# Sort stage of a graph network on one core: the next step's key one-hots move to the middle of a step, and TensorE counts late records before the next keys

## The chip, the cores and the metric

One core of a Trainium2 chip runs the whole program. The metric is the device time of one execution in microseconds (us): 16866.47 us, the median of three (16853.83 to 16873.19).

## What is computed

A graph of 12,500 nodes and 412,500 edges, sorted by destination, goes through four message-passing layers, each followed by a normalisation:

```python
x = _layernorm(x + _L0_gnn_ref(x, src, dst, edge_type_8, ...), axis=-1)            # gated update
x = _layernorm(x + _L1_gnn_ref(x, edge_attr_16, We, be, bias, src, dst, 12500), axis=-1)
x = _layernorm(x + _L2_gnn_ref(x, ..., edge_index, edge_type_8), axis=-1)          # relational, two convolutions
x = _layernorm(x + _L3_gnn_ref(x, edge_index, ...), axis=-1)                       # sheaf layer
```

Before the layers run, the kernel orders the edge records by the group in which their source node lies, within each block of 128 destination nodes, so that later stages find the records in fixed slots. This first stage is the sort, and only it is changed.

## The kernel before

`sort_pass` runs after the loads. The 98 blocks of nodes are taken four at a time (`Q` = 4); this makes 25 quads. A quad has about seven steps (`quad_steps`), 175 in all. In one step each of the four blocks takes `C` = 5 tiles of 128 edges: 20 columns of 128 records. All engines loop over the same steps with loops of their own, and only semaphores set the order between them.

What a step does, with the lines of the profile:

- ScalarE (`prepare`): the keys of the step's 20 columns (L703) and the fields of its records (L717), up to seven steps ahead of GpSimd.
- SyncE (`load_attrs`): four DMAs that load the edges' attributes (L599).
- VectorE, `find(i+1)`: compares the keys of the *next* step with the quad's 40 group numbers and writes one-hots of 128x800 (L903), in one of two buffers. It raises `hot_made`.
- TensorE, `count(i+1)`: waits for `hot_made`, then 12 matmuls with 12 weight loads (L778, L781) that count, for each record, the earlier records with its key. It raises `counted`.
- VectorE, `place(i)`: waits for `counted` of step i (L924), adds the running totals, picks each record's rank (L938), marks the ranks of 128 and over as late (L943, raises `late_made`), makes slots (L944 to L951). It then waits for `late_counted`, makes the places of late records from PSUM (L953 to L959), waits until the ring has room, and writes the destinations (L964, raises `idx_ready`).
- TensorE, `count_late(i)`: waits for `late_made`, 6 small matmuls with 6 weight loads (L788, L790), raises `late_counted`.
- GpSimd: waits for the fields, the attributes and `idx_ready` of the step, then issues 20 indirect DMAs (L688) that scatter 128 records each to DRAM. The ring holds eight steps.

Each engine works strictly in the order of its program. On TensorE the loop of a quad is `count(i+1)`, then `count_late(i)`; one `count` for the first step stands ahead of the loop. On VectorE it is `find(i+1)`, then `place(i)`.

When the steps of quad n+1 are through, the four blocks of quad n are moved: VectorE `columns` (L995 to L1002) and `build` (L987 to L1017), TensorE `turn_cols` (L806), `spread` (L819) and `count_sources` (L827), ScalarE `take_cols` (L731) and `take_rows` (L743, L751), SyncE the loads and stores. Only then do the keys of the next quad's first step come from ScalarE (L703), and VectorE begins that quad with a `find` (L903).

Of the kernel before, what the change touches and what calls it, by code (L numbers as in the profile page):

```python
# [470 lines left out]
def sort_pass(nc, m, e, attr, rec, lines, stream, tail):  # L471

    with ExitStack() as ctx:
# [78 lines left out]
        def quad_range(eng, n):  # L552
            i0 = eng.value_load(m.quad_steps[0:1, bass.ds(n, 1)], min_val=0, max_val=1 << 20)
            i1 = eng.value_load(m.quad_steps[0:1, bass.ds(n + 1, 1)], min_val=1, max_val=1 << 20)
            return i0, i1
# [29 lines left out]
        with nc.Block() as block:  # L585
# [184 lines left out]
            def _(pe):  # L770
                mm = nc.tensor.matmul

                def count(a):
                    now = bass.ds(a & 1, 1)
                    pe.wait_ge(hot_made, a + 1)
                    pe.wait_ge(taken, a + 1)
                    for w in range(2):
                        mm(ps_count[:, now, w, 0:HALF * (C + 1) * NT].squeeze(1), m.upper_b[:, :],  # L778
                           hot_all[:, now, w, :].squeeze(1), start=True, stop=False, skip_group_check=True)
                        for d in range(1, C + 1):  # L780
                            last = mm(ps_sums[:, now, w, :, d:C + 1, :].squeeze(1), m.ones_b[:, :],  # L781
                                      hots_of[:, now, w, :, 0:C + 1 - d, :].squeeze(1), start=False, stop=d == C,
                                      skip_group_check=True)
                    last.then_inc(counted, 1)

                def count_late(i):
                    pe.wait_ge(late_made, i + 1)
                    mm(ps_late_all[:, 0:Q * (C + 1)], m.upper_b[:, :], late_wide[:, :], start=True, stop=False, skip_group_check=True)  # L788
                    for d in range(1, C + 1):
                        last = mm(ps_late_sums[:, :, d:C + 1], m.ones_b[:, :], late_of[:, :, 0:C + 1 - d], start=False,  # L790
                                  stop=d == C, skip_group_check=True)
                    last.then_inc(late_counted, 1)

                def one_quad(n, b):
                    i0, i1 = quad_range(pe, n)
                    pe.wait_ge(rows_taken, b * GROUPS_ALL + 2)
                    count(i0 + n)
                    with pe.Fori(i0, i1) as i:
                        count(i + n + 1)
                        count_late(i)  # L800

                def turn_cols(b, h):
                    pe.wait_ge(codes_made, b + 1)
# [50 lines left out]
            def _(dve):  # L854
# [42 lines left out]
                def find(i, n):  # L897
                    a = i + n
                    now = bass.ds(a & 1, 1)
                    dve.wait_ge(counted, a + 1)  # L900
                    dve.wait_ge(keys_ready, a + 1)
                    shape = [P, Q, C, NT]
                    v.tensor_tensor(hots_of[:, now, :, :, 0:C, :].squeeze(1).rearrange("p w q c g -> p (w q) c g"),  # L903
                                    keys[:, place_of(i), :, :].squeeze(1).unsqueeze(3).to_broadcast(shape),
                                    row[:, :].unsqueeze(1).unsqueeze(1).to_broadcast(shape), ALU.is_equal).then_inc(hot_made, 1)

                def place(i, n):
                    a = i + n
                    now = bass.ds(a & 1, 1)
                    my_keys = keys[:, place_of(i), :, :].squeeze(1)  # L910
                    done = [0]

                    def made_one(ins):
                        done[0] += 1
                        ins.then_inc(step, 1)
                        return done[0]

                    def need(number):
                        dve.wait_ge(step, number)

                    dve.wait_ge(counted, a + 3)
                    halves = lambda x: x.rearrange("p (w q) c g -> p w q c g", w=2)
                    for w in range(2):
                        n_before = made_one(v.tensor_tensor(  # L924
                            halves(before[:, :, :, :])[:, w, :, :, :], ps_before[:, now, w, :, :, :].squeeze(1),
                            base[:, w * HALF:(w + 1) * HALF, :].unsqueeze(2).to_broadcast([P, HALF, C, NT]), ALU.add))
                    n_off = made_one(v.tensor_scalar(off[:, :, :], my_keys, row[:, 0:1], None, ALU.subtract))
                    need(n_before)
                    v.tensor_tensor(base[:, :, :].rearrange("p (w q) g -> p w q g", w=2),
                                    base[:, :, :].rearrange("p (w q) g -> p w q g", w=2),  # L930
                                    ps_total[:, now, :, :, :].squeeze(1), ALU.add).then_inc(taken, 1)
                    n_mine = made_one(v.tensor_tensor(before[:, :, :, :], before[:, :, :, :],
                                                      hots_of[:, now, :, :, 0:C, :].squeeze(1)
                                                      .rearrange("p w q c g -> p (w q) c g"), ALU.mult))
                    need(n_off)
                    n_inside = made_one(v.tensor_scalar(inside[:, :, :], off[:, :, :], 0.0, None, ALU.is_ge))
                    need(n_mine)
                    n_rank = made_one(v.tensor_reduce(rank[:, :, :], before[:, :, :, :], AX.X, ALU.add))  # L938
                    need(n_inside)
                    n_here = made_one(v.scalar_tensor_tensor(here[:, :, :], off[:, :, :], float(NT), inside[:, :, :],  # L940
                                                             ALU.is_lt, ALU.mult))
                    need(n_rank)
                    v.tensor_scalar(late[:, :, :], rank[:, :, :], float(P), None, ALU.is_ge).then_inc(late_made, 1)  # L943
                    n_slot = made_one(v.scalar_tensor_tensor(slot[:, :, :], rank[:, :, :], float(NT), my_keys, ALU.mult, ALU.add))  # L944
                    need(n_slot)
                    need(n_here)
                    n_away = made_one(v.tensor_tensor(away[:, :, :], slot[:, :, :], trash[:, :, :], ALU.subtract))
                    need(n_away)
                    n_part = made_one(v.tensor_tensor(part[:, :, :], away[:, :, :], here[:, :, :], ALU.mult))
                    need(n_part)  # L950
                    n_whole = made_one(v.tensor_tensor(whole[:, :, :], part[:, :, :], trash[:, :, :], ALU.add))  # L951
                    dve.wait_ge(late_counted, i + 1)
                    n_over = made_one(v.tensor_tensor(over[:, :, :], ps_late,  # L953
                                                      late_base[:, :].unsqueeze(2).to_broadcast([P, Q, C]), ALU.add))
                    need(n_over)
                    n_over = made_one(v.tensor_tensor(over[:, :, :], over[:, :, :], slot[:, :, :], ALU.subtract))
                    v.tensor_tensor(late_base[:, :], late_base[:, :], ps_late_total, ALU.add)
                    need(n_over)
                    n_over = made_one(v.tensor_tensor(over[:, :, :], over[:, :, :], late[:, :, :], ALU.mult))  # L959
                    need(n_over)  # L960
                    need(n_whole)
                    dve.wait_ge(scattered, i + 1)
                    dve.sem_inc(step, -LINKS)
                    v.tensor_tensor(idx[:, place_of(i), :, :].squeeze(1), whole[:, :, :], over[:, :, :], ALU.add)\  # L964
                        .then_inc(idx_ready, 1)
                    assert done[0] == LINKS, done

                def one_quad(n):
                    i0, i1 = quad_range(dve, n)
                    dve.wait_ge(idx_ready, i0)  # L970
                    v.memset(base[:, :, :], 0.0)
                    v.tensor_scalar(row[:, :], m.iota[:, 0:NT], row_first[:, bass.ds(n, 1)], None, ALU.add)\
                        .then_inc(base_made, 1)
                    dve.wait_ge(base_made, n + 1)
                    find(i0, n)
                    with dve.Fori(i0, i1) as i:
                        find(i + 1, n)
                        place(i, n)
                    dve.sem_inc(taken, 1)

# [1563 lines left out]
```

## Time and profile before

| what | value |
|---|---|
| time, median of three | 16866.47 us |
| the profiled execution's own time | 16982.69 us |
| its span | 16980.9 us |
| TensorE busy in matmuls, share of the span | 11966.6 us, 70% |
| VectorE | 10827.2 us, 64% |
| ScalarE | 8090.0 us, 48% |
| GpSimd | 5157.6 us, 30% |
| mean granted TensorE clock | 0.793 of full speed |

The profile is of one execution. Engines are named PE (TensorE matmuls), PEld (its weight loads), DVE (VectorE), ACT (ScalarE), POOL (GpSimd) and SP (SyncE). A row of the timeline gives the start and the duration in us, engine, line, operation, the tensors as out<-in, how many instructions were merged, and in square brackets how long the engine stood idle before it and who ended that. "remote" and "issue" there mean that the profile names no instruction as the releaser. The end of a matmul is modelled in the records, not observed. The share of busy time is a mean over stages with different limits, so the sort is read for itself.

### The profile page before, as it was taken

To read this page: it belongs to the slowest core of one execution; us is meant where nothing else is said; L and a number is where in the kernel's file an instruction comes from. 1 tells how busy PE (TensorE), PEld (TensorE's weight loads), DVE (VectorE), ACT (ScalarE), POOL (GpSimd) and SP (SyncE) were. 2 spreads that over 40 slices of the span, in tenths; PEclk is the share of its full clock that TensorE was granted. 3 is DMA by queue.
4 is the path that set the end of the run, shared out by engine and by line. 5 is a ranking of instruction groups with operands and counts; after the bars stand their busy time and mean duration, and the time that the engine had idled before them with its cause. 6 is when DMAs were issued, how large, how long until landed. Compare 5 with 4: busy or idle time off the path is not lost. (4 is left out here: it accounts for less than half of the span.)

```text
span 16980.9 us, 429738 instructions
## 1 busy us (share of the span) xinstructions
PE 11966.6 (70%) x146289; PEld 8288.4 (49%) x146290; DVE 10827.2 (64%) x19718; ACT 8090.0 (48%) x16130; POOL 5157.6 (30%) x4771
## 2 busy tenths in 40 slices
PE   1234434344344344799799998997996999999998
PEld 0011111111111111466688886665664888888887
DVE  3233333333333333688788887887886989999998
ACT  1233424334244244566466664665664555555554
POOL 1655656655666666100111111000000111111111
PEclk8555555555555555899899998999998999999998
DMA  7122212222122222688222222887885223333222
GB/s 208 47 58 73 80 50 80 59 73 80 51 80 74 59 80 74 185 229 229 91 106 106 106 106 93 233 235 198 235 234 133 85 82 85 85 84 85 84 85 69
DMA packets 1721891, 1905.31 MB, mean 112 GB/s; under 512 B 981549, under 2 KB 1429103, under 8 KB 1696207
## 3 DMA queue, kind: packets, MB, share of 16 engines
q1 hardware_dynamic: 1602775, 1863.79, 36.9%
q0 software_dynamic: 116864, 39.75, 1.5%
q14 instruction: 149, 1.22, 0.0%
q10 hardware_dynamic: 2078, 0.15, 0.0%
q8 instruction: 25, 0.41, 0.0%
HBM read 1449.57 MB, written 453.42 MB: 112 GB/s over the span
## 5 line engine op out<-in xcount | busy, mean ns | idle before, releaser
L688 POOL DMA_INDIRECT rec<-sort_ring,sort_idx x3520 | 4039.9, 1148 | 2803.1 <-issue 1494.7
L1381 DVE TENSOR_TENSOR e_full<-e_feats,e_masks 128x3840 bf16<-128x3840 bf16 x1179 | 2524.5, 2155 | 349.7 <-ACT e_feats L1339 308.5
L1294 PE MATMUL e_acc<-e_full,e_sel 128*128 128x384 bf16 (+1 forms) x11760 | 2120.7, 327 | 266.2 <-DVE e_full L1381 266.2
L778 PE MATMUL sort_ps_count<-sort_hot,upper_b 128*128 x400 | 230.4, 576 | 2731.0 <-DVE sort_hot L903 2251.4
L1530 PE MATMUL e_acc<-e_outer,e_sel 128*128 128x272 f32 x7840 | 1896.7, 397 | 3.9 <-DVE e_outer L1625 3.9
L1337 ACT CAST e_masks<-e_kind 128x1280 bf16<-128x1280 fp8e4 x1179 | 1482.5, 1257 | 628.6 <-DVE e_full L1381 579.4
L731 ACT CAST sort_cols_t<-sort_ps_late 120x256 f16<-120x256 f32 x98 | 39.7, 405 | 3443.4 <-remote 2219.1
L1530 PEld LDWEIGHTS e_acc<-e_outer,e_sel 128*128 128x128 f32 x7840 | 1459.1, 190 | 281.2 <-issue 4.1
L953 DVE TENSOR_TENSOR sort_over<-sort_ps_late,sort_late_base 128x20 f32<-128x20 f32 x175 | 30.8, 176 | 2452.1 <-remote 2137.3
L1294 PEld LDWEIGHTS e_acc<-e_full,e_sel 128*128 128x128 fp8e4 x11760 | 1060.7, 97 | 929.0 <-issue 293.6
L751 ACT ACTIVATE sort_made<-sort_ps_count,sort_window_bias 128x1024 fp8e4<-128x1024 f32 (+1 forms) x1274 | 1378.5, 1154 | 71.5 <-PE sort_ps_rows L819 25.3
L778 PEld LDWEIGHTS sort_ps_count<-sort_hot,upper_b 128*128 128x128 bf16 x400 | 51.0, 127 | 2748.9 <-issue 2748.9
L819 PE MATMUL sort_ps_count<-sort_rows,sort_window 3*128 3x512 f16 x2548 | 1260.4, 614 | 118.4 <-ACT sort_made L751 52.2
L1625 DVE TENSOR_TENSOR e_outer<-e_recb,e_feats 128x2720 f32<-128x2720 f32 x393 | 1172.9, 2984 | 0.0
L1281 PEld LDWEIGHTS e_got<-own,e_hot 128*128 128x128 fp8e4 x34578 | 1037.8, 95 | 201.3 <-issue 86.0
L2100 ACT CAST sheaf_xt<-sheaf_ps_xt 102x512 bf16<-102x512 f32 x981 | 574.0, 585 | 1127.6 <-PE sheaf_ps_xt L2174 1109.9
L1281 PE MATMUL e_got<-own,e_hot 128*128 128x48 bf16 x34578 | 1063.6, 183 | 54.2 <-DMA e_hot<-stream 46.1
L2201 PE MATMUL sheaf_ps_v<-w3v,sheaf_hid 128*128 128x32 f32 x7840 | 1056.6, 279 | 0.0
L2225 PE MATMUL sheaf_by_src<-sheaf_msg,sheaf_hot_t 128*128 128x16 bf16 x33939 | 1006.1, 169 | 0.0
L2201 PEld LDWEIGHTS sheaf_ps_v<-w3v,sheaf_hid 128*128 128x128 f32 x7840 | 973.7, 195 | 61.2 <-issue 5.4
L2225 PEld LDWEIGHTS sheaf_by_src<-sheaf_msg,sheaf_hot_t 128*128 128x128 bf16 x33939 | 970.3, 96 | 1.9 <-issue 1.9
L2376 DVE TENSOR_SCALAR sheaf_hot_t<-sheaf_codes,sheaf_code 128x384 bf16<-128x384 f16 x3829 | 928.9, 313 | 0.0
(463 smaller groups left out, 22824.8 us busy)
## 6 DMA issues: line engine op xcount, KB each, us to landing
e_hot<-stream SPq DMA_DIRECT2D x888, 480.0 KB, 3.8
stream<-sort_made SPq DMA_DIRECT2D x98, 2568.0 KB
e_sel<-stream SPq DMA_DIRECT2D x1176, 160.0 KB, 2.8
e_st<-stream SPq DMA_DIRECT2D x99, 1888.0 KB, 7.3
sheaf_gather<-stream SPq DMA_DIRECT2D x393, 384.0 KB, 3.1
e_hot<-stream SPq DMA_DIRECT2D x294, 448.0 KB, 3.5
tail<-sort_made SPq DMA_DIRECT2D x98, 660.0 KB
sheaf_by_dst<-tail SPq DMA_DIRECT2D x491, 128.0 KB, 3.0
```

The lines of the kernel that those rows point to most:

```text
L688: nc.gpsimd.indirect_dma_start(out=rec[q], out_offset=bass.IndirectOffsetOnAxis(ap=idx[:, s, q, c:c + 1], axis=0), in_=ring[:, s, q, c, :] ...
L751: nc.scalar.activation(out, row_bank(n)[:, 0:count, :], ACT.Relu, bias=window_bias[:, w:w + 1], saturate=False).then_inc(rows_taken, 1)
L819: last = mm(row_bank(n)[:, k:end, :], window[:, w, :], rows[h][:, first + k:first + end, what, :], start=True, stop=True)
L1281: last = mm(got[q & 1][:, n * 3 * D:(n + 1) * 3 * D], now[:, at * P:(at + 1) * P], rows, start=k == 0, stop=k == spread - 1)
L1294: last = mm(acc[h][:, 0:cols_all], now[:, n * P:(n + 1) * P], full[q & 1][:, n, :], start=j == 0, stop=j == NT - 1)
L1337: nc.scalar.copy(masks[q & 1][:, :, :, :], kinds.unsqueeze(3).to_broadcast([P, BATCH, TYPES, D]))
L1381: v.tensor_tensor(full[q & 1][:, :, 0:cols].rearrange("p j (t k f) -> p j t k f", t=TYPES, k=3), feats[q & 1][:, :, :, :].unsqueeze(2).to_ ...
L1530: last = mm(acc[h][:, 0:cols], sel[q & 1][:, n, :], outer[q & 1][:, n, :], start=j == 0, stop=j == NT - 1)
L1625: v.tensor_tensor(outer[q & 1][:, :, :].rearrange("p j (w f) -> p j w f", f=D), recb[h][:, js, 0:AW].unsqueeze(3).to_broadcast(shape), fea ...
L2201: last = mm(ps_v[:, at:at + 2 * D], hid[s & 1][:, c * P:(c + 1) * P], m.w3v[:, :], start=False, stop=True, skip_group_check=True)
L2225: last = mm(src_sums((5 * j >> 1) + r), now_t[:, c, r * P:(r + 1) * P], parts[:, p, c, 1, :], start=False, stop=False, skip_group_check=True)
L2376: last = v.tensor_scalar(hot_t[SET[q]][:, c, :], codes[:, :], code[q][:, c:c + 1], None, ALU.is_equal)
```

## The change

Two places change. In VectorE's program `find(i + 1, n)` goes from the head of a step to a place inside `place(i, n)`: behind the slots (L951) and ahead of the wait for `late_counted` (L952 before). In TensorE's loop `count_late(i)` goes ahead of `count(i + n + 1)`. No instruction is added or removed; the `find` and the `count` of a quad's first step stay ahead of the loops.

```diff
                     with pe.Fori(i0, i1) as i:
+                        count_late(i)
                         count(i + n + 1)
-                        count_late(i)
...
                     n_whole = made_one(v.tensor_tensor(whole[:, :, :], part[:, :, :], trash[:, :, :], ALU.add))
+                    find(i + 1, n)
                     dve.wait_ge(late_counted, i + 1)
...
                     find(i0, n)
                     with dve.Fori(i0, i1) as i:
-                        find(i + 1, n)
                         place(i, n)
```

## Rows read from the trace of the kernel before

**Rows 1.** Window, the sort: PE, PEld, DVE, ACT, POOL busy; clock, DMA share, GB/s.

```profile
300.00:6850.00 6550.00, 2651.24 (x8993) 787.80 (x8993) 2150.39 (x4585) 2318.59 (x3632) 4039.95 (x3520) 0.52 0.23 67
```

**Rows 2.** Groups by line in the sort: count, busy, mean ns, idle before, releasers.

```profile
L688 POOL DMA_INDIRECT rec<-sort_ring,sort_idx x3520 | 4039.9, 1148 | 2803.1 <-issue 1494.7 <-DVE sort_idx L964 1080.1 <-DMA sort_ring<-in_attr 211.8
...
L953 DVE TENSOR_TENSOR sort_over<-sort_ps_late,sort_late_base 128x20 f32<-128x20 f32 x175 | 30.8, 176 | 2452.1 <-remote 2137.3 <-issue 314.5 <-PE sort_ps_late L790 0.3
```

**Rows 3.** Timeline, the end of one quad's steps and the next quad's start.

```profile
3166.57 0.99 DVE L903 TENSOR_TENSOR sort_hot<-sort_keys,sort_row 128x800 f32 x1 [33.73 <-ACT sort_keys L703]
...
3323.69 0.18 DVE L953 TENSOR_TENSOR sort_over<-sort_ps_late,sort_late_base 128x20 f32<-128x20 f32 x1 [37.16 <-issue]
...
3326.21 0.47 PE L806 MATMUL sort_ps_late<-ident_h,sort_cols 128*120 128x128 f16 x2 [40.03 <-issue]
...
3438.98 1.27 ACT L751 ACTIVATE sort_made<-sort_ps_count,sort_window_bias 128x1024 fp8e4<-128x1024 f32 x1
...
3450.05 0.99 DVE L903 TENSOR_TENSOR sort_hot<-sort_keys,sort_row 128x800 f32 x1 [34.22 <-ACT sort_keys L703]
```

**Rows 4.** Timeline, GpSimd's waits within that quad and at the next.

```profile
3264.55 1.54 POOL L688 DMA_INDIRECT rec<-sort_ring,sort_idx  x1 [8.11 <-DVE sort_idx L964]
...
3460.84 1.55 POOL L688 DMA_INDIRECT rec<-sort_ring,sort_idx  x1 [79.74 <-DVE sort_idx L964]
```

**Rows 5.** Timeline, a step without a wait: VectorE and TensorE.

```profile
3000.44 1.05 DVE L924 TENSOR_TENSOR sort_before<-sort_ps_count,sort_base 128x400 f32<-128x400 f32 x2
...
3003.91 0.18 DVE L943 TENSOR_SCALAR sort_late<-sort_rank 128x20 bf16<-128x20 f32 x1
...
3004.67 0.18 DVE L951 TENSOR_TENSOR sort_whole<-sort_part,sort_trash 128x20 f32<-128x20 f32 x1
...
3006.52 0.99 DVE L903 TENSOR_TENSOR sort_hot<-sort_keys,sort_row 128x800 f32 x1 [0.71 <-issue]
...
3007.43 1.05 DVE L924 TENSOR_TENSOR sort_before<-sort_ps_count,sort_base 128x400 f32<-128x400 f32 x2
...
3007.88 0.58 PE L778 MATMUL sort_ps_count<-sort_hot,upper_b 128*128 x1 [3.40 <-issue]
...
3009.65 1.21 PE L781 MATMUL sort_ps_count<-sort_hot,ones_b 128*128 x5
```

**Rows 6.** Timeline, two steps that wait: last late matmuls and L953.

```profile
3011.17 0.27 PE L790 MATMUL sort_ps_late<-sort_late,ones_b 128*128 128x20 bf16 x5
...
3014.71 0.18 DVE L953 TENSOR_TENSOR sort_over<-sort_ps_late,sort_late_base 128x20 f32<-128x20 f32 x1 [2.88 <-remote]
...
3021.19 0.27 PE L790 MATMUL sort_ps_late<-sort_late,ones_b 128*128 128x20 bf16 x5
...
3057.55 0.18 DVE L953 TENSOR_TENSOR sort_over<-sort_ps_late,sort_late_base 128x20 f32<-128x20 f32 x1 [35.74 <-remote]
```

**Rows 7.** Timeline, VectorE at L953 and L903 in the quad of rows 3.

```profile
3184.95 0.18 DVE L953 TENSOR_TENSOR sort_over<-sort_ps_late,sort_late_base 128x20 f32<-128x20 f32 x1 [2.57 <-issue]
...
3221.07 0.18 DVE L953 TENSOR_TENSOR sort_over<-sort_ps_late,sort_late_base 128x20 f32<-128x20 f32 x1 [29.04 <-remote]
...
3222.82 0.99 DVE L903 TENSOR_TENSOR sort_hot<-sort_keys,sort_row 128x800 f32 x1 [0.71 <-issue]
...
3262.50 0.18 DVE L953 TENSOR_TENSOR sort_over<-sort_ps_late,sort_late_base 128x20 f32<-128x20 f32 x1 [34.15 <-remote]
```

**Rows 8.** SyncE at L599, windows 3176:3180 and 3192:3262: count, min/median/max ns.

```profile
L599 SPq FUSED_REGOPS  x5: 108/138/138, 3176.3 to 3178.5; - x5
...
L599 SPq FUSED_REGOPS  x15: 3/700/1388, 3195.0 to 3261.7; - x15
```

**Rows 9.** Waits of VectorE in the sort: us in total, times, longest us.

```profile
DVE sort_before L924 <- PE sort_ps_count L781: 31.4, 24, 1.4
```

**Rows 10.** GpSimd's three first steps of that quad (by line); TensorE's count beside them.

```profile
L688 POOL DMA_INDIRECT rec<-sort_ring,sort_idx x60: 963/967/1712, 3177.3 to 3255.5; - x60
...
3178.43 0.58 PE L778 MATMUL sort_ps_count<-sort_hot,upper_b 128*128 x1 [3.38 <-DVE sort_hot L903]
```

## The prediction, made before the changed kernel was built or run

> **What bounds the kernel now.** I read the windows first: the sort takes 6,550 us of the 16,981 and no engine is busy in it for more than 62% (GpSimd, 4,040 us); TensorE's granted clock there is 0.52, its lower level of 1.2 GHz for nearly all of the stretch [rows 1]. So waits bound it. The groups by line say which: GpSimd issues 3,520 scatters and stands idle for 2,803 us. 0.30 us ahead of each is its own spacing (1,056 us), and 307 us come before the first, so some 1,440 us remain in which it starves, mostly for `idx` of L964. VectorE stands idle for 2,452 us at L953, where the code waits for `late_counted` alone [rows 2].
>
> Who sets the length of a quad is seen in one of the 25. Its steps last from the first L903 (3166.6) to the last L953 (3323.7), 157 us; 2.5 us later TensorE turns the columns; ScalarE's last L751 is at 3439.0 and the next quad's L903 at 3450.1 [rows 3]. So a quad is a chain of steps (157 us) and of a move (126 us) that both run through VectorE, TensorE and ScalarE. GpSimd waits 8 us within the quad and 80 us at the start of the next [rows 4]: it isn't the bound, and feeding it earlier is worth nothing as long as that chain is no shorter. The chain's steps are where the edit lies.
>
> A step has two speeds. Without a wait it goes round in 6.99 us (L924 at 3000.44 and at 3007.43) and VectorE sets this: the count that its `find` releases is over at 3010.86, long before it is asked for at the next step [rows 5]. With a wait it is different: the last late matmuls stand in the records at 3011.17 and 3021.19, and L953, which waits for nothing but their semaphore, starts 3.5 us and 36 us behind [rows 6]. In the quad of rows 3 the waits are 0, 2.6, 29.0, 34.2, 0, about 3 and 37.2 us [rows 3, 7]; 98 us a quad on average, from three long ones.
>
> What is slow there is TensorE's completion as a whole, not the late count. From one L953 to the next is 41.4 us (3221.07 to 3262.50), in which TensorE has 24 weight loads and matmuls of a count and 12 of a late count, over 1 us for each. That something shared with GpSimd's scatter stream holds it up is my reading: it comes once GpSimd has issued without a pause for a few us, it goes after GpSimd has starved, and in the same stretch SyncE's register instructions take a median of 0.70 us instead of 0.14 [rows 7, 8].
>
> The Trainium skill, Perfetto Trace Analysis, Per-engine timelines, says that the end of a matmul in a profile is worked out from its size and is not observed, and that its semaphore follows when PSUM has acknowledged the writes; the trace agrees. By that rule the wait at L953 can be TensorE's own work, so the order of its work matters; were the recorded ends true, the edit could not touch that wait and the sum would be the steps without a wait alone.
>
> **The change, part by part.** Nothing is added or removed, so all is order.
>
> (1) *Steps without a wait.* Today find(i+1) stands ahead of place(i), and its count runs beside the whole of place(i). Afterwards the find stands behind L951 and the next place must wait for the count. From L924 to the end of L951 is 4.41 us; then the sequencer's work for the find (0.7 us of idle stands before L903 today with the loop's branch in it, none where work hides it; I take 0.25), the find 0.99, from its end to L778 0.37, the count from 3007.88 to 3010.86, 2.98, and 0.05 to VectorE: 9.05 us against 6.99 [rows 5]. L953 to L964 and the branch, some 2.2 us, now hide behind the count, but the count is longer. That is +2.05 us for each such step: four of seven in the quad, 100 in all, +205 us. Bounds: 0 (if the count still came in time) and 2.5 (if the sequencer's 0.7 is exposed). The cover that is lost is place(i); late next is `counted` at L924, which today waits only at a quad's first step [rows 9].
>
> (2) *Steps with a wait.* Both orders put the same 36 TensorE instructions between two steps, and each order has a stretch in which VectorE alone works. Today: L953 to the end of the find, 2.75 us, and 0.36 to TensorE, 3.1 us of the 41.4. Afterwards: from `counted` to `late_made`, L924 at 3000.44 to L943's end at 3004.09, 3.65 us and 0.1 for two hand-overs [rows 5, 7]. So +0.65 us for three of seven steps, 75 in all: +50 us. The long wait doesn't go; a third of it (12 of 36) stays at L953 and the rest reappears at L924. `idx` of a step comes earlier by the 24 instructions of the count, yet I book nothing for it, since GpSimd's slack hides it (above).
>
> (3) *End of a quad.* The last step's late count comes before the count that nobody uses. VectorE's `columns` (2.5 us from L953 to L806 [rows 3]) then run beside that count. Where it is slow they are hidden (-2.5 us), where it is fast it takes 3 us itself (+0.5). I take -1.2 us by 25: -30 us. The stretch up to ScalarE's last L751 stays.
>
> (4) *Queues behind the moved wait.* Behind L924 on VectorE now stand place and find; behind the count on TensorE stands count_late, which needs the same place. ScalarE's keys for i+1 are asked for some 5.5 us later than today, so no wait is added there, and SyncE and GpSimd issue what they did. Nothing.
>
> Sum: 205 + 50 - 30 = +225 us: 16,982.7 to 17,208 in the profiled execution's own time. That execution stands 116 us above the timed median, and I take this as its own cost and unchanged: 16,866 + 225 = **17,091 us**, 1.3% slower. With the bounds of (1) this case holds 16,880 to 17,200.
>
> **The rivals.**
>
> *Faster: counts slip into GpSimd's idle time.* `idx` needs only 12 slow instructions instead of 36. If TensorE can do the 24 of the count in the short pauses in which the hold-up is gone, the slow steps are shortened instead of rearranged. For it: the hold-up comes and goes with GpSimd [rows 4, 7], so which instructions fall in it is a matter of order. Against it: earlier `idx` keeps GpSimd busier and makes fewer pauses. One such count a quad is worth 24/36 of 38.3 us, 25.5 us, by 25, 640 us; with the +225 the time is 16,450. The limit is GpSimd's starving, 1,440 us.
>
> *Slower than forecast: counts fall out of the fast stretch.* In this quad GpSimd starts at 3177.3, and the count of 3178.43 runs in 3 us right after; the hold-up begins only 4 to 5 us later [rows 7, 8, 10]. Moved behind place, every count starts some 5.5 us after the point at which it starts today, and the second one comes into the slow stretch. If one count a quad goes from 3 to 25.5 us, that is 22.5 us by 25, 560 us more: 17,650. It decides from the point at which the pause after a start is shorter than two steps.
>
> *No change.* The hold-up might be a matter of profiling, and the timed runs bound elsewhere, by GpSimd. Against it: the profiled execution is only 116 us longer, while L953 alone waits 2,452 us, and GpSimd's 4,040 + 1,056 us don't fill the sort. Or (1) is met by an equal gain in (2). Then 16,866. The Trainium skill, NOTIFIC, Constraints, capacities, measured rates, says that writing a trace record costs an engine no cycle; by it this rival would be nearly out. No row here shows an execution without the profiler.
>
> **How the numbers follow.** The forecast has 0.45, the worse case 0.13, the faster one 0.29, no change 0.13. What a measurement can tell from no change is 0.2%, 34 us. So faster 0.29, same 0.13, slower 0.58. The likeliest case's own range is 16,880 to 17,200. Eight in ten needs both signs: down to 16,500, which leaves half of the faster case below it (0.14), and up to 17,500, which leaves part of the worse case above it (0.06).
>
> **What the profile after would show.** (1) L924 waits for L781 at every step, not 24 times; a step without a long wait takes about 9.0 us from L924 to L924. (2) The idle time at L953 falls to about a third of 2,452 us and about 1,600 us appear at L924; from one slow step to the next it is still 41 to 42 us. (3) L806 follows the last L781 directly. (4) The first three steps of a quad are longer or shorter, which tells the two rivals apart; GpSimd's total of idle time moves with the sort's length, as its busy time stays at 4,040 us. Outside the sort, 16,981 - 6,850 us, nothing moves. The prediction is wrong if a quad's steps shrink while the sum of both waits falls clearly below today's, or if the waits at L924 stay under 1 us.

## The result, and the profile after

| | before | after |
|---|---|---|
| time, median of 8 runs each, same chip | 16869.83 us (16849.08 to 16887.03) | 17306.3 us (17220.75 to 17392.09) |
| profiled execution: span | 16980.9 us | 17334.7 us |

The ratio is 1.0266, 95% interval 1.0241 to 1.0291: the change makes the kernel 436 us slower. 225 us were forecast. The direction was right and the time lies in the forecast range of 16,500 to 17,500, but above the likeliest case's own 17,200.

The two traces differ by 354 us, nearly all of it in the sort. The page of the kernel after (first rows, busy time by engine) and its window of the sort, which ends about 330 us later than that of [rows 1]:

```profile
span 17334.7 us, 429738 instructions
...
PE 12015.1 (69%) x146289; PEld 8320.8 (48%) x146290; DVE 10837.6 (63%) x19718; ACT 8089.2 (47%) x16130; POOL 5020.4 (29%) x4771
```

```profile
300.00:7180.00 6880.00, 2679.09 (x8997) 801.29 (x8997) 2159.55 (x4585) 2319.43 (x3636) 3904.44 (x3520) 0.52 0.22 64
```

The work is the same and so is the granted clock in the sort, 0.52 of full speed; what grew is waiting. The groups by line, kernel after, VectorE, ScalarE and GpSimd in the sort (L953 of before is now L954):

```profile
L924 DVE TENSOR_TENSOR sort_before<-sort_ps_count,sort_base 128x400 f32<-128x400 f32 x350 | 184.7, 570 | 2104.4 <-remote 1486.3 <-issue 433.4 <-PE sort_ps_count L781 184.7
...
L954 DVE TENSOR_TENSOR sort_over<-sort_ps_late,sort_late_base 128x20 f32<-128x20 f32 x175 | 30.2, 173 | 661.6 <-remote 551.5 <-issue 110.1
...
L731 ACT CAST sort_cols_t<-sort_ps_late 120x256 f16<-120x256 f32 x98 | 39.5, 403 | 3733.6 <-remote 3156.3 <-PE sort_ps_late L806 527.8 <-DMA lines<-sort_cols_t 49.1
...
L688 POOL DMA_INDIRECT rec<-sort_ring,sort_idx x3520 | 3904.4, 1109 | 3268.1 <-DMA sort_ring<-in_attr 1445.2 <-issue 1197.8 <-ACT sort_ring L717 339.4
```

The long wait moved from L953 (2,452 us [rows 2]) to L924, as forecast, but both together went from 2,486 to 2,766 us. ScalarE's L731 (the columns that TensorE turned) waits 3,734 us for 3,443 before.

Where the 354 us lie is seen when each of the 25 quads is cut in three: *six cycles* (from the first L924 to the seventh), *last step* (the rest of the time from the quad's first L903 to its last `idx`) and *move* (from there to the next quad's first L903). These are means over the quads, worked out from the starts of those lines in each trace; a cycle of 12 us or more I call slow.

| us a quad | six cycles | last step | move | sum | slow cycles in 150 |
|---|---|---|---|---|---|
| before | 119.3 | 31.7 | 109.4 | 260.4 | 59 |
| after | 139.1 | 20.1 | 114.1 | 273.4 | 83 |

Summed up, steps and last steps are +206 us in 25 quads, the 24 moves between them +112, and the stretch from the last `idx` to the end +35: 354 us. The 24 slow cycles more aren't spread evenly: the second cycle of a quad is slow in none of the 25 quads before and in 19 after, the fifth in 7 and in 13, the sixth in 2 and in 19; the fourth is slow in 25 before and in 7 after.

One quad of the kernel after, timeline of VectorE (start, duration, engine, line, ..., idle time before):

```profile
2191.28 1.06 DVE L924 TENSOR_TENSOR sort_before<-sort_ps_count,sort_base 128x400 f32<-128x400 f32 x2 [3.47 <-PE sort_ps_count L781]
...
2200.66 1.06 DVE L924 TENSOR_TENSOR sort_before<-sort_ps_count,sort_base 128x400 f32<-128x400 f32 x2 [2.63 <-issue]
...
2226.83 1.05 DVE L924 TENSOR_TENSOR sort_before<-sort_ps_count,sort_base 128x400 f32<-128x400 f32 x2 [19.36 <-issue]
...
2243.51 0.18 DVE L954 TENSOR_TENSOR sort_over<-sort_ps_late,sort_late_base 128x20 f32<-128x20 f32 x1 [10.82 <-remote]
...
2276.63 1.06 DVE L924 TENSOR_TENSOR sort_before<-sort_ps_count,sort_base 128x400 f32<-128x400 f32 x2 [32.10 <-remote]
...
2285.98 1.06 DVE L924 TENSOR_TENSOR sort_before<-sort_ps_count,sort_base 128x400 f32<-128x400 f32 x2 [1.35 <-PE sort_ps_count L781]
...
2298.67 1.06 DVE L924 TENSOR_TENSOR sort_before<-sort_ps_count,sort_base 128x400 f32<-128x400 f32 x2 [5.87 <-remote]
...
2345.01 1.05 DVE L924 TENSOR_TENSOR sort_before<-sort_ps_count,sort_base 128x400 f32<-128x400 f32 x2 [31.36 <-remote]
```

The first cycle, 9.38 us, is a step without a long wait (6.99 before [rows 5]). The second is 26.2 us long and the third 49.8: the count of 2206.9 comes into the hold-up, in the step that was still fast in [rows 7]. And the end of that quad, timeline of TensorE, VectorE and ScalarE:

```profile
2353.02 1.21 PE L781 MATMUL sort_ps_count<-sort_hot,ones_b 128*128 x5
...
2363.11 0.18 DVE L954 TENSOR_TENSOR sort_over<-sort_ps_late,sort_late_base 128x20 f32<-128x20 f32 x1 [12.23 <-remote]
...
2365.55 0.47 PE L806 MATMUL sort_ps_late<-ident_h,sort_cols 128*120 128x128 f16 x2 [11.33 <-issue]
...
2379.45 0.37 ACT L731 CAST sort_cols_t<-sort_ps_late 120x256 f16<-120x256 f32 x1 [175.15 <-remote]
```

By the records TensorE had all counts behind it at 2354.2 and turned the columns at 2365.6; ScalarE, which waits for nothing else that is late, gets them 13.9 us later. Mean time from a quad's last `idx` to L731: 4.5 us before, 11.9 after.

### The profile page after: what moved, and what is told of

Read it like the earlier page. It is cut to its first block and busy times, and to the rows that moved or that the text cites. A ratio compares the mean times of both kernels' runs of the same rounds, so it can differ in the third digit from the quotient of the medians.

```text
span 17334.7 us, 429738 instructions
## 1 busy us (share of the span) xinstructions
PE 12015.1 (69%) x146289; PEld 8320.8 (48%) x146290; DVE 10837.6 (63%) x19718; ACT 8089.2 (47%) x16130; POOL 5020.4 (29%) x4771
## 5 line engine op out<-in xcount | busy, mean ns | idle before, releaser
L688 POOL DMA_INDIRECT rec<-sort_ring,sort_idx x3520 | 3904.4, 1109 | 3268.1 <-DMA sort_ring<-in_attr 1445.2
L788 PE MATMUL sort_ps_late<-sort_late,upper_b 128*128 128x24 bf16 x175 | 35.2, 201 | 2785.5 <-issue 2332.2
L731 ACT CAST sort_cols_t<-sort_ps_late 120x256 f16<-120x256 f32 x98 | 39.5, 403 | 3733.6 <-remote 3156.3
L924 DVE TENSOR_TENSOR sort_before<-sort_ps_count,sort_base 128x400 f32<-128x400 f32 x350 | 184.7, 570 | 2104.4 <-remote 1486.3
L819 PE MATMUL sort_ps_count<-sort_rows,sort_window 3*128 3x512 f16 x2548 | 1260.7, 615 | 100.4 <-issue 47.2
```

The lines of the kernel that those rows point to most:

```text
L688: nc.gpsimd.indirect_dma_start(out=rec[q], out_offset=bass.IndirectOffsetOnAxis(ap=idx[:, s, q, c:c + 1], axis=0), in_=ring[:, s, q, c, :] ...
L819: last = mm(row_bank(n)[:, k:end, :], window[:, w, :], rows[h][:, first + k:first + end, what, :], start=True, stop=True)
```

## The experiments

My theory after the comparison: TensorE's completions are held up while GpSimd scatters; the change adds 2 us to each free step, lets one more count a quad fall into the hold-up, and puts the quad's last count, which no step uses, between the last late count and the turning of the columns. The rivals stand with each run. Lines of VectorE's over group and of L924 shift a little in some kernels. The cuts of all runs, as above:

| us a quad | six cycles | last step | move | sum | slow | ratio to before, 95% |
|---|---|---|---|---|---|---|
| order on TensorE alone | 135.0 | 12.7 | 113.7 | 261.5 | 82 | 1.0001 (0.997 to 1.0032) |
| one-hots moved alone | 141.7 | 37.6 | 105.7 | 285.0 | 119 | 1.0348 (1.0291 to 1.0406) |
| after, no unused count | 137.3 | 18.7 | 107.3 | 263.3 | 82 | 1.0068 (1.0041 to 1.0095) |
| before, no unused count | 116.9 | 12.1 | 116.2 | 245.3 | 59 | 0.9776 (0.973 to 0.9821) |
| before, late count twice | 146.8 | 24.4 | 101.5 | 272.7 | 90 | 1.0182 (1.0141 to 1.0222) |
| no unused count, TensorE's order | 135.4 | 13.2 | 106.9 | 255.5 | 84 | 0.9955 (0.9929 to 0.9981) |
| after, one-hots behind `late` | 138.3 | 12.0 | 113.0 | 263.3 | 73 | 1.0065 (1.0033 to 1.0098) |
| before, pause | 120.8 | 9.8 | 99.5 | 230.2 | (101) | 0.9638 (0.9601 to 0.9675) |
| after, pause | 98.6 | 31.5 | 100.4 | 230.5 | (65) | 0.9624 (0.9592 to 0.9655) |
| no unused count, pause | 100.6 | 10.3 | 119.7 | 230.6 | (78) | 0.9625 (0.9595 to 0.9656) |
| before, quarter pause | 119.5 | 22.0 | 106.8 | 248.2 | 63 | 0.9789 (0.9732 to 0.9845) |
| no unused count, half pause | 105.5 | 19.1 | 102.6 | 227.2 | (83) | 0.9758 (0.9729 to 0.9787) |

In brackets: there a cycle over 12 us is mostly a wait for GpSimd, no hold-up. The runs come from four comparisons, each with the kernel before beside it, whose median was 16,989 us for the first four rows, 16,963 for the next four, 17,008 for the next three and 16,652 for the last; the changed kernel was compared at 16,870. So ratios from different comparisons are less sure against each other than their intervals say, and where it matters the difference of the traces is given too.

### The two halves of the change

```diff
 # order on TensorE alone
                     with pe.Fori(i0, i1) as i:
+                        count_late(i)
                         count(i + n + 1)
-                        count_late(i)
```

> One half of the change alone: TensorE counts a step's late records first and the next step's keys behind them; VectorE still makes the next keys' one-hots at the head of a step. My theory: the one-hots are ready long before TensorE comes to them, so a step without a wait stays near its 7 us (within +0.5 us, at most +50 us in 100 of them); the unused last count of each quad still stands between the last late count and the turning of the columns, as in the changed kernel, so the moves keep their +112 to +148 us. Sum +110 to +200 us, ratio 1.007 to 1.012. Rival 1, the order on TensorE has nothing to do with the moves (they are longer because the steps end otherwise): the ratio is within 0.998 to 1.003. Rival 2, the order of the counts is the whole cost, the one-hots none: 1.024 or more.

```diff
 # one-hots moved alone
+                    find(i + 1, n)
                     dve.wait_ge(late_counted, i + 1)
...
                     with dve.Fori(i0, i1) as i:
-                        find(i + 1, n)
                         place(i, n)
```

> The other half alone: the next keys' one-hots in the middle of a step, TensorE's order as before (keys first, late records behind them). My theory: the late count of a free step now waits for one-hots that are made 1 us later than its records, and for the 24 instructions on them (about 2 us), so VectorE waits some 2.9 us ahead of its over group in each of 100 free steps, of which the one-hots at the head (1 us) come off: +190 to +290 us; the unused last count stands ahead of the last late count, as before, so the moves are as before (within 30 us). Ratio 1.010 to 1.018. Rival, that the place of the one-hots costs nothing and the whole cost lies in TensorE's order: within 0.997 to 1.003.

Neither came out as I expected. The order alone is free (1.0001), the one-hots alone cost more than the whole change (1.0348, some 590 us). The groups by line, VectorE, of the order alone and then of the one-hots alone:

```profile
L924 DVE TENSOR_TENSOR sort_before<-sort_ps_count,sort_base 128x400 f32<-128x400 f32 x350 | 184.8, 570 | 1765.6 <-remote 1540.9 <-issue 161.6 <-PE sort_ps_count L781 63.1
...
L953 DVE TENSOR_TENSOR sort_over<-sort_ps_late,sort_late_base 128x20 f32<-128x20 f32 x175 | 30.5, 174 | 630.5 <-remote 517.8 <-issue 105.6 <-PE sort_ps_late L790 7.0
```

```profile
L954 DVE TENSOR_TENSOR sort_over<-sort_ps_late,sort_late_base 128x20 f32<-128x20 f32 x175 | 31.3, 179 | 3090.3 <-remote 2734.9 <-PE sort_ps_late L790 204.1 <-issue 151.3
```

The zero of the order alone is a sum. The cycles lose 15.7 us a quad (82 slow cycles for 59; the second cycle is slow in 24 quads), the last step gains 19.0, since its `idx` has 12 held-up instructions ahead of it for 36, and the move loses 4.3: ScalarE's L731 comes 9.8 us behind the last `idx` for 4.5. The moves' part of my theory holds (+103 us in the moves, +42 behind the last `idx`), and the rival that order and moves have nothing to do with each other is right only in the total. What the change then costs on top is the place of the one-hots: +11.9 us a quad against the order alone. With TensorE's old order the one-hots in the middle put a late count behind a count behind the one-hots. The fast cycles become 10.9 us long, and only 31 of 150 cycles stay under 12 us.

### The count that no step uses

```diff
 # after, no unused count; before likewise
-                    with pe.Fori(i0, i1) as i:
+                    with pe.Fori(i0, i1 - 1) as i:
                         count_late(i)
-                        count(i + n + 1)
+                        count(i + 1)
+                    count_late(i1 - 1)
...
-                    with dve.Fori(i0, i1) as i:
+                    with dve.Fori(i0, i1 - 1) as i:
                         place(i, n)
+                    place(i1 - 1, n, more=False)
```

ScalarE's keys for it go as well.

> The changed kernel without the count that no step uses: the one-hots and the count of keys for a step beyond the quad's last are not made, 24 TensorE instructions a quad fewer, the output the same. My theory: these 24 stand between the last late count and the turning of the columns in the stretch in which TensorE is held up, and they are the 4 to 8 us by which ScalarE's first copy of the columns came later in the moves: the moves go back by 100 to 150 us and the profiled time stands 200 to 260 us above before, ratio 1.012 to 1.018. Rival 1 (the moves are longer because GpSimd's scatters lie otherwise in time): within 30 us of the changed kernel, ratio 1.024 to 1.029. Rival 2 (all TensorE work in that stretch costs by the instruction, so what goes comes back whole): 24 instructions by 1.2 us by 25 = -700 us, ratio 0.985.

> The kernel before without the same unused one-hots and count. There they stand ahead of the last late count, for which VectorE waits 22 us on average in the last step of a quad (547 us in 25). My theory: by number of instructions (24 of 36) two thirds of that wait go, some 14 us a quad or 350 us, unless the moves give part of it back: ratio 0.978 to 0.990. Rival 1, the hold-up delays completions until the scatters thin out, whatever the number of instructions: within 0.997 to 1.003. Rival 2, only the profile holds TensorE up: less than 2 us a quad, ratio 0.997 to 1.000.

After: 1.0068, below my 1.012 to 1.018. The 24 instructions a quad, with their one-hots, are worth 285 us between the traces (some 330 by the two ratios), more than my 100 to 150 and less than half of the 700 that they would cost by number. The moves are the part I had priced, and they give 162 us (114.1 to 107.3 a quad); the steps give 81 and the stretch behind the last `idx` 41. The same place in this kernel's trace as above, timeline of VectorE, then TensorE and ScalarE:

```profile
2229.65 0.18 DVE L960 TENSOR_TENSOR sort_over<-sort_ps_late,sort_late_base 128x20 f32<-128x20 f32 x1 [12.18 <-remote]
...
2231.86 0.47 PE L811 MATMUL sort_ps_late<-ident_h,sort_cols 128*120 128x128 f16 x2 [14.77 <-DVE sort_cols L1008]
...
2235.34 0.37 ACT L735 CAST sort_cols_t<-sort_ps_late 120x256 f16<-120x256 f32 x1 [136.16 <-issue]
```

From the over group to ScalarE's copy it is 5.7 us; with the unused count it was 16.3. The late count waits 12.2 us in both. Before: 0.9776, at the lower edge of my theory's 0.978 to 0.990. The last step falls by 19.6 us, of which the move gives 6.8 back, and the slow cycles stay 59. The wait ahead of the over group:

```profile
L958 DVE TENSOR_TENSOR sort_over<-sort_ps_late,sort_late_base 128x20 f32<-128x20 f32 x175 | 30.8, 176 | 1879.9 <-remote 1616.1 <-issue 263.2 <-PE sort_ps_late L794 0.6
```

Both rivals of that run are out, also the one that the profile holds TensorE up: the timed runs gain the 370 us.

### A price for an instruction in the hold-up

```diff
-                    mm(ps_late_all[...], m.upper_b[:, :], late_wide[:, :], start=True, stop=False, ...)
-                    for d in range(1, C + 1): ...
+                    for _ in range(2):
+                        mm(ps_late_all[...], m.upper_b[:, :], late_wide[:, :], start=True, stop=False, ...)
+                        for d in range(1, C + 1): ...
```

> The kernel before with the late count of each step made twice into the same result: 12 TensorE instructions more a step, nothing else. It prices an instruction in the stretch in which TensorE is held up. My theory (each instruction there takes 1.1 to 1.4 us): 13 to 17 us for each of the some 75 steps a sort that wait, +60 us for the 100 others (0.6 us each): +1,000 to +1,300 us, ratio 1.060 to 1.080; less if longer steps thin out the scatters. Rival, the last completion is late by a fixed time, however many instructions stand before it: +60 to +100 us, ratio 1.003 to 1.006.

1.0182 lies between the two and refutes both. The waits ahead of the over group grew from 2,452 to 2,953 us and the slow cycles from 59 to 90, but the mean of a slow cycle fell from 37.8 to 35.0 us. The longest cycle went from 50.5 to 55.6 us and the longest wait from 43.4 to 48.6: 5 us for 12 more instructions, not 13 to 17. So the hold-up isn't a price by the instruction without limit. My reading, not tested further: it ends when GpSimd has emptied what was given to it, and what a longer step changes is mostly how many steps fall in it.

### Which step falls in

```diff
 # no unused count, TensorE's order: on top of "before, no unused count"
-                        count(i + 1)
                         count_late(i)
+                        count(i + 1)
 # after, one-hots behind late
                     v.tensor_scalar(late[...]).then_inc(late_made, 1)
+                    find(i + 1, n)
                     n_slot = ...
...
-                    find(i + 1, n)
                     dve.wait_ge(late_counted, i + 1)
```

> The kernel before without the unused count, with TensorE's order of the change on top (late records first, then the next keys; the one-hots stay at the head). In the run of the order alone the quad's last step gained 19 us and the six cycles ahead of it lost 16, above all the second (13.9 us for 9.3: the keys' count, behind the late records, comes into the hold-up). Without the unused count the last step has no more to gain. My theory: the loss of the cycles is left, +10 to +16 us a quad against the kernel without the unused count (0.978): ratio 0.993 to 1.002. Rival, the order is neutral here too: 0.974 to 0.981.

> The changed kernel with the next keys' one-hots some 0.8 us further up: directly behind the late records, ahead of slot, away, part and whole. TensorE counts the late records while they are made. My theory: in a free step VectorE waits at L924 for the keys' count, and this comes 0.8 us sooner: -55 to -100 us against the changed kernel, ratio to before 1.018 to 1.024. Rival 1, that wait is not set by the one-hots' end but by TensorE's pace: within 1.025 to 1.029. Rival 2, the sooner count leaves one step a quad out of the hold-up: -250 us or more, 1.012 or less.

With nothing left to gain in the last step, TensorE's order costs what its cycles lose: 0.9955 for 0.9776, 84 slow cycles for 59. The second is the telling one: the one-hots 0.8 us further up recover 212 us of the changed kernel's trace, 1.2% (2.0% by the two ratios, which come from two comparisons), not the 0.3 to 0.6% of the shorter chain. Timeline of VectorE at the start of a quad:

```profile
2112.89 1.06 DVE L924 TENSOR_TENSOR sort_before<-sort_ps_count,sort_base 128x400 f32<-128x400 f32 x2 [3.47 <-PE sort_ps_count L781]
...
2121.55 1.06 DVE L924 TENSOR_TENSOR sort_before<-sort_ps_count,sort_base 128x400 f32<-128x400 f32 x2 [1.89 <-PE sort_ps_count L781]
...
2131.10 1.06 DVE L924 TENSOR_TENSOR sort_before<-sort_ps_count,sort_base 128x400 f32<-128x400 f32 x2 [2.80 <-PE sort_ps_count L781]
```

The free cycle is 8.66 us for 9.38, and the second count is through ahead of the hold-up (9.55 us for 26.2). Slow cycles: 73 for 83; the second is slow in 13 quads for 19. The six cycles are in sum only 0.8 us shorter, as the fourth is slow again in all quads; 8.1 of the 10.1 us a quad come out in the last step. From its L924 to its `idx` this takes 12 us or more in 2 quads for 17. With the cycles that is 75 slow steps for 100: rival 2 of that run, one step a quad out of the hold-up, at 212 us for its 250.

### The hold-up taken away

```diff
                                     in_=ring[:, s, q, c, :], in_offset=None).then_inc(landed[at & 1], 16)
+                            pool.wait_ge(paused, u * C + at + 1)
+                            pool.sem_inc(passed, 1)
+                            nc.gpsimd.memset(pause[:, :], 0.0).then_inc(paused, 1)
```

> The kernel before, with a pause in GpSimd's scatters: after each group of 4 it fills a scratch tile of 128x1024 float32 with zeros, which nothing reads (5 a step, about 1.2 to 1.5 us each by estimate). My theory, that TensorE is held up by the dense stream of scatters: with gaps in it TensorE's instructions get through, VectorE's waits ahead of the over group (2,452 us) fall by a third or more, and GpSimd's added 1.1 to 1.3 ms lies in its idle time; ratio 0.960 to 1.000. Rival, the hold-up has nothing to do with how dense the scatters are: its stretch gets longer with GpSimd's, the waits grow, ratio 1.02 to 1.06.

0.9638: GpSimd is given 855 us more to do, and the kernel is 600 us faster. Groups by line in the sort, GpSimd and VectorE, kernel before with the pause:

```profile
L690 POOL DMA_INDIRECT rec<-sort_ring,sort_idx x3520 | 4042.9, 1149 | 1318.5 <-issue 1179.4 <-POOL sort_pause L695 128.6 <-DMA rec<-sort_ring,sort_idx 7.9
L695 POOL MEMSET sort_pause<- 128x1024 f32 x880 | 855.0, 972 | 0.2
...
L958 DVE TENSOR_TENSOR sort_over<-sort_ps_late,sort_late_base 128x20 f32<-128x20 f32 x175 | 30.4, 173 | 194.6 <-remote 187.4 <-PE sort_ps_late L795 7.0
```

The wait of [rows 2], 2,452 us, is down to 195. The scatters take as long as ever (1.15 us each); only their stream has a gap of 1.1 us (0.97 for the zeros, 0.17 ahead of the next scatter) behind every four, for 0.30 before. TensorE's granted clock isn't what changed: it is 0.53 in this sort for 0.52. By the cuts above the gain lies in the last step and the move (31.7 to 9.8 and 109.4 to 99.5 us a quad); the six cycles are as long as before, since GpSimd now sets them. SyncE shows the same. Its register instructions at the attributes' loads, count, min/median/max ns, in the middle of a quad, first of the kernel after, then of the kernel with the pause (where that line is L600):

```profile
L599 SPq FUSED_REGOPS  x13: 13/698/701, 2230.8 to 2285.2; - x13
```

```profile
L600 SPq FUSED_REGOPS  x15: 21/138/158, 1845.0 to 1907.0; - x15
```

Then the change itself, and the unused count, with the hold-up gone, and two shorter pauses:

> The changed kernel with the same pause in GpSimd's scatters (128x1024 zeros behind each group of 4), to be held against the kernel before with the pause (ratio 0.964, in which VectorE's waits ahead of the over group went from 98 to 8 us a quad). My theory: the change costs what it does mostly because it puts TensorE's instructions elsewhere in the hold-up; with the hold-up gone there are left some 2 us in each of the three first steps of a quad, the later ones wait for GpSimd anyway: +50 to +150 us, ratio to before 0.966 to 0.973. Rival, the change costs by its longer chain in each step, held up or not: +2.7% stay, ratio 0.988 to 0.992.

> The kernel before without the unused count of each quad and with the pause in the scatters. My theory: without the hold-up the 24 instructions are worth their plain 2 us a quad, and GpSimd bounds the last steps: 0 to -50 us against the pause alone, ratio 0.960 to 0.965. Rival, the two gains come from different places and multiply: 0.942.

> The kernel before with a quarter of the pause: 128x256 zeros behind each group of 4 scatters, by estimate 0.25 us for 0.97. GpSimd's stretch gets 0.7 us x 880 = 630 us shorter than with the long pause. Theory 1, the hold-up goes with the density: part of it is back, VectorE's waits ahead of the over group are 20 to 60 us a quad (98 before, 8 with the long pause), ratio 0.960 to 0.985. Theory 2, any break in the stream lets TensorE through: waits stay at 8 to 15 us and the shorter GpSimd stretch is gained, ratio 0.935 to 0.955.

> The kernel before without the unused count and with half the long pause (128x512 zeros behind each group of 4 scatters; 0.33 us were measured for 256 columns and 0.97 for 1024, so about 0.55). GpSimd's stretch is 880 x 0.42 = 370 us shorter than with the long pause. Theory 1, the hold-up is mostly gone at 0.55 us: VectorE's waits ahead of the over group are 10 to 40 us a quad and the shorter GpSimd stretch is partly gained: ratio 0.945 to 0.962. Theory 2, the hold-up is still there, as with 0.33 us (88 us a quad): the gain is that of the unused count and of the short pause, ratio 0.963 to 0.975.

After with the pause: 0.9624. The change costs nothing there, less even than I had left for it. Its own mark is still in the trace (VectorE's L924 and over group; the same lines as above, shifted by five):

```profile
1826.22 1.05 DVE L929 TENSOR_TENSOR sort_before<-sort_ps_count,sort_base 128x400 f32<-128x400 f32 x2 [2.63 <-PE sort_ps_count L786]
...
1832.01 0.17 DVE L959 TENSOR_TENSOR sort_over<-sort_ps_late,sort_late_base 128x20 f32<-128x20 f32 x1
...
1835.66 1.06 DVE L929 TENSOR_TENSOR sort_before<-sort_ps_count,sort_base 128x400 f32<-128x400 f32 x2 [2.63 <-PE sort_ps_count L786]
```

A free cycle is 9.44 us, and every step waits 2.6 us for its count; but GpSimd now sets a quad's length (140 scatters and 35 pauses), 230 us in all three kernels with the long pause. So the 2 us a step are hidden, and the unused count is worth nothing either (0.9625). My theory for that run had 0.960 to 0.965. A quarter of the pause brings nearly all of the hold-up back:

```profile
L958 DVE TENSOR_TENSOR sort_over<-sort_ps_late,sort_late_base 128x20 f32<-128x20 f32 x175 | 30.8, 176 | 2198.6 <-remote 2031.7 <-issue 166.2 <-PE sort_ps_late L795 0.7
```

2,199 us or 88 a quad are more than the 20 to 60 that I expected, at a ratio (0.9789) inside my range: so that there is a gap isn't enough. Whether its length counts or the lower rate of scatters that comes with it no run takes apart: in each of these runs both change together. The half pause, which stands on the kernel without the unused count, has the shortest quad of all (227.2 us, with waits of 65 us a quad ahead of the over group) and the lowest time, 16236.89 us (16190.82 to 16279.14). But the kernel before ran at 16,652 us beside it, against 16,963 to 17,008 beside the other pauses, so its ratio is 0.9758, and I can't rank it against the long pause. Neither theory of that run holds as it stood: the waits lie between the two, the ratio at the upper edge of the second. Why the kernel before is so much faster in that one comparison stays open; the kernels with the long pause gave 16,351, 16,357 and 16,360 us on two chips. All four are faster than both kernels of this case.

## Why the prediction was right or wrong

**What bounds the kernel.** Right: the chain of steps and move, and inside it TensorE's completions, held up beside GpSimd's scatters. The pause shows it: with a gap in the stream the wait at L953 goes, and with it 3.6% of the time. That the hold-up would be a matter of profiling is out: it is the timed runs that gain. "Feeding it earlier is worth nothing" was half the truth about GpSimd: it wasn't the bound, yet how densely it issued its scatters set how long the waits of the chain were.

**(1) Steps without a wait.** The mechanism and price held: 9.05 us were forecast, 9.38 is the median of the fast cycles after (6.98 before), and L924 waits at each of the 175 steps. The number of such steps failed: 91 cycles under 12 us became 67. **(2) Steps with a wait.** That "the rest reappears at L924" held (2,104 us; 27% of the old wait, forecast as a third, stays ahead of the over group). The step of the prediction that failed is that it took four steps a quad as free and three as slow, after the change as before, and priced each kind by itself (+2.05 us by 100, +0.65 us by 75). The edit changes which steps are slow: 83 cycles for 59. The six cycles grew by 19.8 us a quad, 495 us in all, where (1) and (2) had 255. The 2.4 us of a fast cycle make 218 us of it in the 91 that were fast; the other 277 us come with the slow cycles. The runs of the order alone (second cycle slow in 24 quads) and of the one-hots 0.8 us further up (25 slow steps fewer) show that a step's place against the start of the hold-up decides. The worse rival had this mechanism, "If one count a quad goes from 3 to 25.5 us", at +560 us on top. It came at about half of that; a slow cycle is 34.2 us after for 37.8, and in most quads the fourth became fast, but why no run shows.

The last step of a quad then hid this failure in the sum. It is 11.6 us a quad shorter (290 us), and the prediction booked nothing for it: its late count has 12 held-up instructions ahead of it and no longer 36. The kernel before without the unused count shows the same gain (31.7 to 12.1 us) at the same 59 slow cycles. So (1) and (2) came out near by luck: +255 forecast, +495 - 290, that is +206, measured.

**(3) End of a quad** failed too, and in sign where the move is concerned: -30 us forecast, +112 in the 24 moves between quads, and with the +35 from the last `idx` to the end, in which the last move lies, +148 (how much of the 35 is that move's I can't tell). I wrote that `columns` "run beside that count. Where it is slow they are hidden". I had weighed only VectorE's 2.5 us against the count's end, and not that the count ahead of `turn_cols` runs at the held-up pace for ScalarE too: L731 comes 7.4 us later on average. Leaving the unused count out brings L731 back to 3.9 us and the moves to 107.3. In the sum this term is 178 us off and the other two 49 the other way: 225 + 178 - 49 = 354, what the traces show. The cut between last step and move is mine. If the end of a quad is taken whole, with the 290 us of the last step, it gained 142 us, and the excess of the sum lies in the cycles, 495 for 255.

**The rest.** The timed difference is 436 us, 82 more than that of the traces. I took the 116 us by which the profiled execution stood above the median (113 above that of the eight runs) as unchanged; after the change they are 30 us (17,336.5 against 17,306). No run shows why, but a kernel whose steps fall on either side of an edge may well shift when anything is timed otherwise: in five comparisons the kernel before had medians of 16,652 to 17,008 us, and those with the long pause agreed within 0.1%. The upper end of the likeliest case's own range, 17,200, was also too high for its working: the bounds of (1), 0 and 2.5 us, end at 17,136. **(4)** is not settled. With `idx` earlier, GpSimd's idle time is now put down to the attributes' loads (1,445 us, 212 before in the sort) and no longer to `idx` (1,080 before). With the long pause it is 1 to 309 us, so these waits go with the hold-up of SyncE; what they cost by themselves no run took apart.

**"What the profile after would show".** (1) right, (2) right in its first half (662 us), but 2,104 us at L924 for "about 1,600"; a fully held step is 49.8 us in the quad shown and up to 50.6 in others; before it was up to 50.5, while I had measured one of 41.4. (3) wrong: L806 follows the last L781 by 11 us in the quad shown, since `columns` wait for the late count's hold-up. (4) half right: the second cycle told it, 9.3 us on average before and 21.3 after, but GpSimd's busy time fell, from 4,040 to 3,904 us. Behind GpSimd's last scatter 24 us were added, for the nothing that I had expected.

## What to carry to other kernels

When one engine's waits come and go with another's activity, don't price an edit step by step: ask which steps lie on which side of the edge, since 0.8 us in the order of a step was worth 1.2% here between the traces. Look for dead work that stands in such a stretch first (24 TensorE instructions a quad, with their one-hots: 2.2%), and test whether the stretch itself can be thinned: a memset of zeros behind every four scatters was worth 3.6%, more than any reordering. And count for every engine behind a moved instruction, not only for the one that waits for it.

## What the runs showed of the hardware

While GpSimd issues indirect DMAs without a gap (1.27 us from one to the next), 12 late instructions of TensorE take 12 to 14 us until VectorE goes on behind their semaphore, and SyncE's register instructions a median of 0.70 us for 0.14. The records of the matmuls don't show it: the last of a late count ends at 2230.9 in the quad shown of the kernel after, 12.6 us ahead of its L954, and 36 us ahead of L953 in [rows 6], where the count of the keys stands before it. A gap of 1.1 us behind every fourth scatter ends both effects; 0.5 us (0.33 for the zeros, 0.17 ahead of the next scatter) leaves 88 of TensorE's 98 us a quad. The Trainium skill, Perfetto Trace Analysis, Per-engine timelines, says that a matmul's recorded end is worked out from its size and that its semaphore follows when PSUM has acknowledged the writes; the runs agree as far as the time follows the semaphores. What is shared between GpSimd's scatters and the other engines no run here shows.
